# Mamba layer and mixture of experts on one Trainium2 core: another order of loading, another place for the factor A, roots on ScalarE, squares summed by TensorE, two more scatters in each step

## The chip, the cores and the metric

One core of one Trainium2 chip runs the whole program, and the metric is the device time of one execution in microseconds (us). Five engines run their own instruction streams and wait for each other through semaphores: TensorE (PE, with its weight loads as PEld), VectorE (DVE), ScalarE (ACT), GpSimd (POOL) and SyncE (SP), which here only issues DMAs.

## The reference, cut to what matters

```python
x = x + layernorm(mamba(layernorm(x)))      # 16 batches of 256 rows, 256 columns
x = x + layernorm(moe(layernorm(x)))        # 64 experts, 6 of them for each row

# mamba(x)
z, xBC, dt = split(x @ in_proj_w.T)         # 512, 768 and 8 columns
dt  = softplus(dt + dt_bias); A = -exp(A_log); dA = dt * A
xBC = silu(conv(xBC, 4 taps) + conv_b)      # gives x_ssm (8 heads of 64), B, C (128 states)
Y   = sum over earlier rows s of (C_l . B_s) * exp(cumsum(dA)_l - cumsum(dA)_s) * dt_s * x_s
yg  = (Y + x_ssm * D) * silu(z)
out = (yg * rsqrt(mean(yg * yg) + eps) * norm_w) @ out_proj_w.T

# moe(x), every row goes to 6 slots of a buffer with 768 rows for each expert
w, e = top_k(softmax(x @ gate_w.T), 6)
y[row] += w * (silu(buf[e] @ w_gate.T) * (buf[e] @ w_up.T)) @ w_down.T
y += silu(x @ sh_gate.T) * (x @ sh_up.T) @ sh_down.T      # the shared expert
```

## The kernel before

**Phase A** runs the mamba layer, the routing and the scatter of the rows to the experts' buffers. Its loop `for n in range(21): mamba(n)` stands in the program of every engine; step n works on batch n (norm, transposition, first projection), batch n-1 (projections, convolution, decays), n-2 (the product within the sequence), n-3 (output projection, residual), n-4 (the second norm and the router's scores) and n-5 (the choice of experts and their slots). `batch(n, lag)` gives the batch or nothing. The order of the work is written out by hand for each engine, and `need(engine, name, b)` waits until the work called name is done for batch b. Every batch has one PSUM bank use after another (`bank[0]` to `bank[7]`), so many of the waits are for a bank to be read.

What the change touches, by engine:

- SP loads batch 0 of x, six small tensors with the output weights `wo`, the input weights `win`, the other 15 batches of x, and the shared expert's `wsu` and `wsd`. Then it clears the buffer `x_rows` by 64 DMAs of 768 rows each (L380) and the two result buffers `y_rows` (L383).
- POOL first makes the constants (L485 to L524; `const_pool` counts them), then in every step the roots for the norms by a power of -1/2 (L555 for the first norm, L578 for the second, L562 for the output's), the gate `yg` (L568, L571), the sum of squares over the four blocks `sq` to `sqs` (L584, L587), the product `M0` for half of the heads (L595) and the indirect DMAs that scatter rows to `x_rows` (L539). A batch has 12 of these scatters. `sent(n)` counts how many have been issued by the end of step n: `PACE` = 10 in a step from step `LATE` + 1 = 8 on, 12 in a step from step 16 on. `scatter_slots(n, place)` spreads them over five places of the step, two at each and the rest at the last. What is left after step 20 follows at once: 192 - 140 = 52. The first scatter waits for all 64 clears.
- PE waits at its start for the constants of POOL and DVE, for `win` and for the small loads. In a step it multiplies `sqs` by a column of ones (two products, L818), makes the running sums of dA with the triangle `tri` (L866 to L868 transposed, L878 and L879 straight), and spreads them with `pick` over the heads (L699).
- DVE starts with the negative A (L1301) and the scaling of `wo` by `normw` (L1303), and only then takes the moments of batch 0. In a step it multiplies dt by A (L1444), splits the transposed running sum into three bf16 parts (L1479 to L1483), forms the biases of the exponentials (L1372), runs the convolution's taps (L1337), multiplies `M` by the scores (L1405, L1414) and plans the slots (L1462 to L1506).
- ACT runs the exponentials and silu's and loads its function tables for them (L1171, L1207).

**The shared expert** is done by PE for one batch at a time, 24 + 12 matmuls (`shared_up`, `shared_down`), with two products on DVE (`shared_hid`) and silu and copy on ACT. Batches 0 to 5 are done inside steps 17 to 20 (`SIDE`). Batches 6 to `EARLY` - 1 = 12 follow right after step 20, ahead of `phase_a_over`, which waits for the last scatter. The rest, 13 to 15, comes after the experts.

**Phase B** runs the 64 experts on rows loaded from `x_rows`. **The last phase** adds up for each batch the experts' result, the shared expert, the norm and the residual; `units_at(i)` says ahead of which batch i a batch of the shared expert is taken by ACT and DVE.

```python
L528  steady, drain = min(n, NB - 1) - LATE, max(0, n - NB + 1)
L529  return max(0, min(PACE * steady + 12 * drain, 12 * NB))
...
L323  return [u for u in range(EARLY, NB + 1) if max(0, 3 * (u - EARLY) - 5) == i]
```

Of the kernel before, what the change touches and what calls it, by code (L numbers as in the profile page):

```python
# [60 lines left out]
LATE = 7  # L61
PACE = 10
# [3 lines left out]
EARLY = 13  # L66
# [11 lines left out]
                a_cum_ps=1, a_cumT_ps=1, a_dec0_ps=1, a_dec1_ps=1, a_dec2_ps=1, a_dec3_ps=1, a_dec4_ps=1,  # L78
                a_dec5_ps=1, a_xs0_ps=1, a_y0_ps=1, a_out0_ps=1, a_xs1_ps=1, a_y1_ps=1, a_out1_ps=1, a_ms_ps=1,
                a_hT_ps=1, a_lg_ps=1, a_pos_ps=1),  # L80
    scalar=dict(a_xT=1, a_tap0=2, a_tap1=2, a_tap2=2, a_hi=1, a_Gm=1, a_exp0=2, a_exp1=2, a_exp2=2, a_exp3=2,
                a_exp4=4, a_exp5=4, a_xs0=1, a_xs1=1, a_sp=3, a_ldt=1, a_xn=2, a_hx=2, a_sq=1, a_hT=1, a_e64=3,
                a_BC=1, a_zs0=1, a_zs1=1, a_x=1),
    vector=dict(a_conv0=6, a_conv1=6, a_conv2=6, a_dtx=1, a_dA=2, a_bias=1, a_parts=3, a_MA=1, a_MC=1, a_yd0=2,
                a_yd1=2, a_o1=4, a_o2=2, a_x1=2, a_hm=6, a_nm=6, a_lg=1, a_top=6, a_plA=4, a_plB=9),
    gpsimd=dict(a_nr=2, a_br=2, a_hr=2, a_yg0=1, a_yg1=1, a_MB=1, a_sqs=2),
# [12 lines left out]
def build(nc, T):  # L99
    ctx = ExitStack()  # L100
    with ctx:
# [11 lines left out]
        ld_x0, ld_x1, ld_w, ld_small, ld_c = (sem("ld_" + n) for n in "x0 x1 w small c".split())  # L113
# [58 lines left out]
        a_nm, a_nb, h_nm, h_nb = (sa(n, [P, TPB]) for n in "a_nm a_nb h_nm h_nb".split())  # L172
# [3 lines left out]
        dtx, dta, dte, dtl, dt = (sa(n, [P, TPB, NH]) for n in "dtx dta dte dtl dt".split())  # L176
# [3 lines left out]
        dA3 = [sa(f"dA3{i}", [P, TPB, 3, LANE]) for i in range(2)]  # L180
        pick = sa("pick", [3 * LANE, NH, P], BF16)
        parts = sa("parts", [3 * LANE, SEQ], BF16)
        parts_r = sa("parts_r", [3 * LANE, SEQ])
# [5 lines left out]
        sqs = sa("sqs", [P, SEQ])  # L189
# [174 lines left out]
        def _(sp):  # L364
            sp.dma_start(x_all[:, 0:TPB * DM].rearrange("p (t d) -> p t d", d=DM),
                         T["x"][0:SEQ].rearrange("(t p) d -> p t d", p=P)).then_inc(ld_x0, 16)
            sp.dma_start(hpar[:], T["hpar"][None, :, :].to_broadcast([P, 3, NH])).then_inc(ld_small, 16)
            sp.dma_start(convp[:], T["convp"]).then_inc(ld_small, 16)
# [4 lines left out]
            sp.dma_start(win[:], T["win"]).then_inc(ld_w, 16)  # L373
            sp.dma_start(x_all[:, TPB * DM:].rearrange("p (t d) -> p t d", d=DM),
                         T["x"][SEQ:].rearrange("(t p) d -> p t d", p=P)).then_inc(ld_x1, 16)
            sp.dma_start(wsu[:], T["wsu"]).then_inc(ld_c, 16)
            sp.dma_start(wsd[:], T["wsd"]).then_inc(ld_c, 16)
            sp.wait_ge(const_pool, 2)
            for e in range(NE):
                sp.dma_start(x_rows[1 + e * CAP:1 + (e + 1) * CAP].rearrange("(p j) c -> p j c", p=P), blank  # L380
                             ).then_inc(st_x, 16)
# [294 lines left out]
        def _(pe):  # L676
# [255 lines left out]
            for n in range(21):  # L932
                mamba(n)
# [723 lines left out]
```

## Time and profile before

| | us |
|---|---|
| three runs | 1185.93, 1186.1, 1192.44; median 1186.1 |
| the profiled execution's own time | 1180.47 |
| its span, first to last instruction | 1178.8 |
| busy: PE / PEld / DVE / ACT / POOL | 1047.4 / 798.5 / 642.7 / 552.7 / 771.5 |

Steps 1 to 20 of phase A take the time from about 24 to 487 us, the rest of the scatters and of the shared expert's early batches goes to 556, the experts to 1101, and the last phase to the end at 1178.8. In the profile's rows, times are us from the start of the span; a tile's name stands as out<-in, and a bracket shows how long the engine sat idle before the instruction and who released it.

### The profile page before, as it was taken

The page shows a single profiled execution, that of the slowest core. Times are in us where ns is not written, and L with a number is a line of the kernel's source. Part 1 is how long each engine was busy: PE and PEld are TensorE (multiplying, and loading weights), DVE is VectorE, ACT ScalarE, POOL GpSimd, SP SyncE. Part 2 cuts the span into 40 slices and gives each one's busy share as a digit, 9 for nine tenths or more (in the row PEclk, how much of TensorE's full clock was granted, in tenths as well). Part 3 has the DMA queues.
Part 4 walks back from the last instruction along what each step waited for, and adds up shares of the span by engine and source line. Part 5 has one row for each costly group of instructions (what it writes and reads, how often), then busy time and mean ns, then how long its engine had stood idle before and what let it go on. Part 6 is the DMA issues. An engine that isn't in the chain of part 4 may idle for free.

```text
span 1178.8 us, 22321 instructions
## 1 busy us (share of the span) xinstructions
PE 1047.4 (89%) x5681; PEld 798.5 (68%) x5698; DVE 642.7 (55%) x1829; ACT 552.7 (47%) x1196; POOL 771.5 (65%) x698
## 2 busy tenths in 40 slices
PE   4899999999999789994999999999998999999820
PEld 3788888887878677784667666667575667666620
DVE  2789999999999843211333344333333343343287
ACT  2888888878878634321232333233232233333132
POOL 4244446888888787775263877665565685776576
PEclk9999999999999898997999999999999999999875
DMA  9999999411112123333586999898797999997555
GB/s 330 414 414 414 415 412 326 163 68 68 69 62 74 68 90 118 129 129 136 148 178 167 204 217 228 186 218 192 163 207 159 203 215 211 196 213 151 98 185 195
DMA packets 136419, 230.86 MB, mean 196 GB/s; under 512 B 14880, under 2 KB 113312, under 8 KB 136224
## 3 DMA queue, kind: packets, MB, share of 16 engines
q1 hardware_dynamic: 94528, 168.88, 42.7%
q0 software_dynamic: 41824, 61.21, 26.3%
q8 instruction: 28, 0.46, 0.2%
q14 instruction: 39, 0.32, 0.1%
HBM read 91.58 MB, written 138.44 MB: 195 GB/s over the span
## 4 chain that ended last, share of the span: by engine, by line
PE 46%; issue 2%; DVE 2%; POOL 2%; ACT 1%; DMA 1%; DVEq 0%; ACTq 0%; POOLq 0%; SPq 0%
PE bank L680 28%; PE bank L972 8%; PE bank L977 6%; PE bank L683 5%; POOL x_rows L539 1%; POOL c_rs L666 1%; ACT cn L1281 0%; DVE c_st L1313 0%; DVE cacc L1594 0%; DVE fin L1603 0%; DMA xg<-x_rows 0%; DMA x_rows<-hx,slot_i 0%; DVE c_nm L1321 0%; DMA out<-fin 0%; DVE xgT L1536 0%
## 5 line engine op out<-in xcount | busy, mean ns | idle before, releaser
L623 POOL DMA_INDIRECT y_rows<-eo,rowid x220 | 341.0, 1550 | 205.2 <-issue 98.1
L680 PE MATMUL bank<-xgT,we_all 128*128 128x384 f32 (+1 forms) x1104 | 300.1, 427 | 4.0 <-DVE xgT L1536 2.6
L680 PEld LDWEIGHTS bank<-xgT,we_all 128*128 128x128 f32 x1104 | 177.6, 189 | 94.1 <-issue 8.1
L539 POOL DMA_INDIRECT x_rows<-hx,slot_i x192 | 199.9, 1041 | 58.6 <-issue 53.9
L680 PE MATMUL bank<-xT,win 128*128 128x256 f32 x640 | 151.4, 384 | 0.0
L1545 DVE TENSOR_TENSOR hid<-sg,bank 128x512 f32<-128x512 f32 x64 | 44.0, 688 | 176.1 <-PE bank L680 176.1
L680 PEld LDWEIGHTS bank<-xT,win 128*128 128x128 f32 x640 | 118.3, 193 | 14.3
L1337 DVE SCALAR_TENSOR_TENSOR acc<-bank,convp,acc 128x253 f32<-128x253 f32 (+2 forms) x288 | 116.1, 472 | 5.7 <-ACT acc L1108 5.6
L1256 ACT ACTIVATE eo<-bank,wrow 128x256 f32<-128x256 f32 x128 | 53.6, 470 | 135.8 <-PE bank L977 121.4
L972 PE MATMUL bank<-we_all,hid 128*128 128x256 f32 x440 | 106.7, 382 | 2.1 <-DVE eo L1566 2.1
L972 PEld LDWEIGHTS bank<-we_all,hid 128*128 128x128 f32 x440 | 84.1, 191 | 28.4 <-issue 2.5
L1249 ACT ACTIVATE sg<-bank 48x512 f32<-48x512 f32 x64 | 37.8, 590 | 127.1 <-PE bank L680 127.1
L680 PE MATMUL bank<-hT_all,wsu 128*128 128x256 f32 (+1 forms) x384 | 87.2, 385 | 2.0 <-issue 2.0
L1247 ACT ACTIVATE sg<-bank 128x512 f32<-128x512 f32 x64 | 38.2, 597 | 95.4 <-PE bank L680 95.4
L680 PEld LDWEIGHTS bank<-hT_all,wsu 128*128 128x128 f32 (+1 forms) x384 | 70.7, 185 | 16.1 <-issue 2.4
L683 PE MATMUL bank<-ident,xg 128*128 128x128 f32 x440 | 64.3, 287 | 13.8 <-DMA xg<-x_rows 12.7
L977 PE MATMUL bank<-we,hid 64*128 64x256 f32 x440 | 72.8, 409 | 0.0
L683 PEld LDWEIGHTS bank<-ident,xg 128*128 128x128 f32 x440 | 48.8, 145 | 35.1 <-issue 20.4
L595 POOL TENSOR_TENSOR M<-M,Gm 128x1024 f32<-128x1024 f32 x16 | 39.6, 2475 | 42.4 <-ACT M L1073 42.3
L1536 DVE COPY xgT<-bank 128x512 f32<-128x512 f32 x64 | 44.3, 692 | 41.0 <-issue 18.7
L1566 DVE TENSOR_SCALAR eo<-bank,wrow 128x256 f32<-128x256 f32 x64 | 30.7, 480 | 62.4 <-issue 54.0
L1355 DVE TENSOR_TENSOR s_hd<-s_sg,bank 128x512 f32<-128x512 f32 x16 | 11.0, 687 | 95.6 <-PE bank L680 50.6
(199 smaller groups left out, 1812.9 us busy)
## 6 DMA issues: line engine op xcount, KB each, us to landing
x_rows<-we_all SPq DMA_DIRECT2D x64, 963.0 KB, 24.7
xg<-x_rows SPq DMA_DIRECT2D x64, 481.5 KB, 3.9
we_all<-in_we SPq DMA_DIRECT2D x64, 368.0 KB, 4.3
y_rows<-we_all SPq DMA_DIRECT2D x2, 4864.0 KB, 46.2
we_all<-in_we SPq DMA_DIRECT2D x64, 128.0 KB
yb<-y_rows SPq DMA_DIRECT2D x32, 256.0 KB, 3.1
we<-in_we SPq DMA_DIRECT2D x128, 48.0 KB
xg<-x_rows SPq DMA_DIRECT2D x28, 160.5 KB, 4.1
```

The source lines that it names most:

```text
L539: pool.indirect_dma_start(x_rows, bass.IndirectOffsetOnAxis(ap=slot_i[f % HRING][:, k:k + 1], axis=0), hx[f % HRING][:, k // TOPK, :], Non ...
L595: pool.tensor_tensor(M0[:, NH // 2:, :], M0[:, NH // 2:, :], Gm[:, None, 0:SEQ].to_broadcast([P, NH // 2, SEQ]), ALU.mult).then_inc(S["a_M ...
L623: pool.indirect_dma_start(y_rows[par], bass.IndirectOffsetOnAxis(ap=idx[:, j:j + 1], axis=0), src[:, j, :], None, bounds_check=YROWS - 1, ...
L680: return nc.tensor.matmul(out, lhsT, rhs, start=first, stop=last)
L683: return nc.tensor.transpose(out, in_, ident[:])
L972: return nc.tensor.matmul(bank[5 + j // 2][:, bass.ts(j % 2, DM)], hd[:, 0, bass.ts(j, P)], we[par][:, KD * GW:], start=j % 2 == 0, stop=F ...
L977: return nc.tensor.matmul(bank[5 + j // 2][:, bass.ts(j % 2, DM)], hd[at, 1, bass.ts(j, P)], we1[par][at, :], start=False, stop=True, skip ...
L1247: f(sg[par][:, 0, :], bank[2][:], ACT.Silu).then_inc(S["e_silu"], 1)
L1256: f(eo[d[2] % EO][:, j, :], bank[5][:, bass.ts(j, DM)], ACT.Copy, scale=wrow[d[2]][:, j:j + 1]).then_inc(S["e_eoa"], 1)
L1337: v.scalar_tensor_tensor(out=acc[:, k, s:], in0=src[:, k % 2 * SEQ:(k % 2 + 1) * SEQ - s], scalar=convp[:, k, KW - 1 - s:KW - s], in1=acc[ ...
L1536: v.tensor_copy(xgT[t[2] % 2][:, 1, :], bank[1][:]).then_inc(S["e_xTv"], 1)
L1545: v.tensor_tensor(hid[par][:, 0, :], sg[par][:, 0, :], bank[3][:], ALU.mult).then_inc(S["e_hid"], 1)
```

## The change

It does several things at once. SP loads batch 0, `win`, the parameters, batch 1, the other weights and then 14 batches; the shared expert's weights go behind the clears. `x_rows` is cleared in two parts, the first 512 rows of all experts and then their last 256; the first scatter waits for the first part only, and the scatter of batch 2 for the second. The constants that step 0 doesn't need are waited for at step 1. The running sum is taken of dt instead of dA, and A is multiplied in behind it, by ACT (in the copy to `parts`), by DVE (in the splitting and in the bias, one instruction more). The two roots of the norms become a logarithm and an exponential on ACT; POOL keeps the multiplications. POOL's two additions of squares go away, and PE takes the squares of the four blocks by eight products. Twelve scatters are issued in a step from step 7 on (`LATE` 6, `PACE` 12), which leaves 24 behind step 20, and `EARLY` is 10, so that six batches of the shared expert come after the experts instead of three.

```diff
-LATE = 7
-PACE = 10
+LATE = 6
+PACE = 12
-EARLY = 13
+EARLY = 10
...
             sp.dma_start(x_all[:, 0:TPB * DM].rearrange("p (t d) -> p t d", d=DM),
                          T["x"][0:SEQ].rearrange("(t p) d -> p t d", p=P)).then_inc(ld_x0, 16)
+            sp.dma_start(win[:], T["win"]).then_inc(ld_w, 16)
...
+            sp.wait_ge(const_pool, 3)
+            for at, j0, j1, done in ((0, 0, WIDE, st_x), (WR, WIDE, CAPT, st_far)):
+                for e in range(NE):
+                    first = 1 + e * CAP + at
+                    sp.dma_start(x_rows[first:first + (j1 - j0) * P].rearrange("(p j) c -> p j c", p=P),
+                                 blank[:, j0:j1]).then_inc(done, 16)
...
+            sp.dma_start(wsu[:], T["wsu"]).then_inc(ld_c, 16)
+            sp.dma_start(wsd[:], T["wsd"]).then_inc(ld_c, 16)
             sp.wait_ge(st_x, NE * 16)
+            sp.wait_ge(st_far, NE * 16)
...
+            def first_factors(b):
+                need(pool, "a_nr", b)
+                pool.tensor_tensor(a_nb[:], a_nm[:], a_rs[:], ALU.mult).then_inc(S["a_nb"], 1)
...
                 if q == 0:
                     pool.wait_ge(st_x, NE * 16)
+                if q == WR // SEQ * 12:
+                    pool.wait_ge(st_far, NE * 16)
...
-                    need(pool, "a_nm", b)
-                    pool.tensor_tensor(a_rs[:], a_ve[:], neghalf[:], ALU.pow).then_inc(S["a_nr"], 1)
...
                 scatter_slots(n, 2)
+                scatter_slots(n, 3)
...
-                    pool.tensor_tensor(h_rst[:], h_ve[:], neghalf[:], ALU.pow).then_inc(S["a_hr"], 1)
...
-                    pool.tensor_tensor(sq[:, 0:2, :].rearrange("p k l -> p (k l)"), sq[:, 0:2, :].rearrange("p k l -> p (k l)"),
-                                       sq[:, 2:4, :].rearrange("p k l -> p (k l)"), ALU.add).then_inc(S["a_sqs"], 1)
-                    pool.tensor_tensor(sqs[:], sq[:, 0, :], sq[:, 1, :], ALU.add).then_inc(S["a_sqs"], 1)
-                scatter_slots(n, 3)
...
-            pe.wait_ge(const_pool, 7)
+            pe.wait_ge(const_pool, 4)
             pe.wait_ge(ld_w, 16)
-            pe.wait_ge(ld_small, 96)
-            pe.wait_ge(const_dve, 1 + XT)
...
                     for t in range(TPB):
-                        last = mm(bank[5][:, t:t + 1], sqs[:, bass.ts(t, P)], ones[:, 0:1])
+                        for k in range(XT):
+                            last = mm(bank[5][:, t:t + 1], sq[:, k, bass.ts(t, P)], ones[:, 0:1], k == 0, k == XT - 1)
...
+                if n == 1:
+                    pe.wait_ge(const_pool, 9)
+                    pe.wait_ge(ld_small, 64)
+                    pe.wait_ge(const_dve, 2 + XT)
                 mamba(n)
...
+                    f(a_ln[:], a_ve[:], ACT.Ln).then_inc(S["a_nr"], 1)
+                    f(a_rs[:], a_ln[:], ACT.Exp, scale=-0.5).then_inc(S["a_nr"], 1)
...
-                    f(parts[0:PR], bank[6][0:PR, 0:SEQ], ACT.Copy).then_inc(S["a_hi"], 1)
+                    f(parts[0:PR], bank[6][0:PR, 0:SEQ], ACT.Copy, scale=negT[0:PR]).then_inc(S["a_hi"], 1)
...
+                    f(h_ln[:], h_ve[:], ACT.Ln).then_inc(S["a_hr"], 1)
+                    f(h_rst[:], h_ln[:], ACT.Exp, scale=-0.5).then_inc(S["a_hr"], 1)
...
-                    v.tensor_tensor(bias[:].rearrange("p t h -> p (t h)"), ldt[b % 2][:].rearrange("p t h -> p (t h)"),
-                                    bank[3][:, 0:TPB * NH], ALU.subtract).then_inc(S["a_bias"], 1)
+                    sums, scaled = (bank[3][:, i * TPB * NH:(i + 1) * TPB * NH].rearrange("p (t h) -> p t h", t=TPB) for i in range(2))
+                    v.tensor_tensor(scaled, sums, negA[:, None, :].to_broadcast([P, TPB, NH]), ALU.mult).then_inc(S["a_bias"], 1)
+                    need(dve, "a_bias", b, 1)
+                    v.tensor_tensor(bias[:], ldt[b % 2][:], scaled, ALU.subtract).then_inc(S["a_bias"], 1)
...
-                    v.scalar_tensor_tensor(out=dt[:], in0=dtx[:], scalar=0.0, in1=dtl[:], op0=ALU.max, op1=ALU.add
-                                           ).then_inc(S["a_dA"], 1)
-                    need(dve, "a_dA", b, 1)
-                    v.tensor_tensor(dA3[b % 2][:, :, :, 0:NH], dt[:, :, None, :].to_broadcast([P, TPB, 3, NH]),
-                                    negA[:, None, None, :].to_broadcast([P, TPB, 3, NH]), ALU.mult).then_inc(S["a_dA"], 1)
+                    for t in range(TPB):
+                        v.scalar_tensor_tensor(out=dt3[b % 2][:, t, :, 0:NH], in0=dtx[:, t, None, :].to_broadcast([P, 3, NH]),
+                                               scalar=0.0, in1=dtl[:, t, None, :].to_broadcast([P, 3, NH]),
+                                               op0=ALU.max, op1=ALU.add).then_inc(S["a_dt3"], 1)
...
-                    v.tensor_tensor(cnt16[:], cnt16[:], chosen[:, 0, :], ALU.add).then_inc(S["a_plA"], 1)
                     need(dve, "a_plA", b, 1)
                     v.tensor_tensor(slots[:], slot, valid[:], ALU.mult).then_inc(S["a_plA"], 1)
-                    need(dve, "a_plA", b, 2)
+                    v.tensor_tensor(cnt16[:], cnt16[:], chosen[:, 0, :], ALU.add).then_inc(S["a_plA"], 1)
+                    need(dve, "a_plA", b, 3)
                     v.tensor_tensor(cnt16[:], cnt16[:], chosen[:, 1, :], ALU.add).then_inc(S["a_plA"], 1)
...
-                    v.tensor_tensor(parts_r[mid], bank[6][mid, 0:SEQ], parts[mid], ALU.subtract).then_inc(S["a_parts"], 1)
+                    v.scalar_tensor_tensor(out=bank[6][mid, SEQ:], in0=bank[6][mid, 0:SEQ], scalar=negT[mid], in1=parts[mid],
+                                           op0=ALU.mult, op1=ALU.subtract).then_inc(S["a_parts"], 1)
```

## Rows read from the trace of the kernel before

**Rows 1.** Stretches: length, busy per engine, PE's granted clock, DMA share, GB/s

```profile
99.80:122.90 23.10, 23.04 (x164) 19.83 (x164) 21.16 (x62) 20.56 (x50) 10.91 (x12) 1.00 1.01 414
221.70:246.10 24.40, 23.27 (x166) 19.97 (x166) 22.59 (x74) 20.47 (x49) 21.18 (x22) 1.00 0.20 72
344.70:370.80 26.10, 23.69 (x166) 20.05 (x166) 25.48 (x78) 20.47 (x50) 22.64 (x23) 1.00 0.18 64
1119.00:1173.40 54.40, 9.20 (x42) 7.20 (x40) 46.77 (x129) 19.40 (x36) 41.84 (x63) 0.64 0.63 205
```

**Rows 2.** Timeline of ACT: the copy of xT in steps 4 and 15

```profile
99.77 0.58 ACT L1194 ACTIVATE xT<-bank 128x512 f32<-128x512 f32 x1
...
370.77 0.58 ACT L1194 ACTIVATE xT<-bank 128x512 f32<-128x512 f32 x1
```

**Rows 3.** Timeline of PE, from step 18 to the first expert

```profile
442.50 5.49 PE L680 MATMUL bank<-wsd,s_hd 128*128 128x256 f32 x12 [2.73 <-DVE s_hd L1358]
...
508.17 5.34 PE L680 MATMUL bank<-hT_all,wsu 128*128 128x256 f32 x24
...
515.94 5.34 PE L680 MATMUL bank<-hT_all,wsu 128*128 128x256 f32 x24
...
556.06 1.54 PE L683 MATMUL bank<-ident,xg 128*128 128x128 f32 x6 [12.66 <-DMA xg<-x_rows]
```

**Rows 4.** Timeline of POOL: step 17, and the last scatter

```profile
410.54 2.36 POOL L595 TENSOR_TENSOR M<-M,Gm 128x1024 f32<-128x1024 f32 x1
...
420.10 1.27 POOL L571 TENSOR_TENSOR yg<-yg,zs 128x512 f32<-128x512 f32 x1
...
549.65 0.97 POOL L539 DMA_INDIRECT x_rows<-hx,slot_i  x1 [0.30 <-issue]
```

**Rows 5.** Timelines of DVE and PE at the start, and two loads (KB, us to landing)

```profile
11.97 0.17 DVE L1301 TENSOR_SCALAR negA<-expA 128x8 f32<-128x8 f32 x1 [11.85 <-POOL base L523]
...
16.99 1.09 PE L683 MATMUL bank<-ident,xn 128*128 128x128 f32 x4 [16.99 <-ACT xn L1167]
...
win<-in_win SPq DMA_DIRECT2D x1, 1288.0 KB, 6.7
...
x_all<-in_x SPq DMA_DIRECT2D x1, 256.0 KB, 2.7
```

**Rows 6.** Timeline of PE in step 10, and sqs's weight loads and products (ns min/median/max)

```profile
222.81 1.00 PE L680 MATMUL bank<-wg,hT_all 128*128 128x64 f32 x8
223.65 0.61 PE L683 MATMUL bank<-ident,xbc 128*128 128x128 f32 x4
...
235.75 0.50 PE L680 MATMUL bank<-ones,sqs 128*128 128x1 f32 x4
236.12 0.27 PE L680 MATMUL bank<-chosen,tri_strict 128*128 128x256 bf16 x1
...
L680 PEld LDWEIGHTS bank<-ones,sqs x64: 190/191/192, 67.9 to 436.9; 128*128 128x128 f32 x64
L680 PE MATMUL bank<-ones,sqs x64: 167/250/250, 68.1 to 436.9; 128*128 128x1 f32 x64
```

**Rows 7.** Timeline of POOL in step 10

```profile
224.75 1.27 POOL L584 TENSOR_TENSOR sq<-sq 128x512 f32<-128x512 f32 x1
...
238.09 0.74 POOL L555 TENSOR_TENSOR a_rs<-a_ve,neghalf 128x2 f32<-128x2 f32 x1
```

**Rows 8.** Lines of DVE and POOL: ns min/median/max, first and last start

```profile
L1506 DVE TENSOR_TENSOR hx<-ec,r x16: 293/818/1351, 128.3 to 486.5; 128x128 f32<-128x128 f32 x16
...
L539 POOL DMA_INDIRECT x_rows<-hx,slot_i x192: 967/973/2076, 185.7 to 549.7; - x192
```

**Rows 9.** Timeline of DVE: a wait in step 10, two products after the experts

```profile
243.02 0.88 DVE L1455 SCALAR_TENSOR_TENSOR x_all<-bank,b_rst,x_all 128x256 f32<-128x256 f32 x2 [0.96 <-POOL c_all L564]
...
1125.37 0.69 DVE L1355 TENSOR_TENSOR s_hd<-s_sg,bank 128x512 f32<-128x512 f32 x1 [4.32 <-PE bank L680]
1125.97 0.41 DVE L1358 TENSOR_TENSOR s_hd<-s_sg,bank 96x256 f32<-96x256 f32 x1
```

More of the change, by code:

```diff
@@ L552, in mamba @@
                 b = batch(n, 0)
-                if b is not None:
-                    need(pool, "a_nm", b)
-                    pool.tensor_tensor(a_rs[:], a_ve[:], neghalf[:], ALU.pow).then_inc(S["a_nr"], 1)
-                    need(pool, "a_nr", b, 1)
-                    pool.tensor_tensor(a_nb[:], a_nm[:], a_rs[:], ALU.mult).then_inc(S["a_nr"], 1)
+                if b:
+                    first_factors(b)
                 scatter_slots(n, 1)
@@ L822, in mamba @@
                     need(pe, "a_top", b)
+                    need(pe, "a_plA", b - 1)
                     need(pe, "a_exp5", b + 3)
@@ L863, in mamba @@
                     need(pe, "a_yd1", b - 1)
-                    need(pe, "a_dA", b)
-                    sums = [dA3[b % 2][:, t].rearrange("p r l -> p (r l)")[:, 0:PR] for t in range(TPB)]
+                    need(pe, "a_dt3", b)
+                    sums = [dt3[b % 2][:, t].rearrange("p r l -> p (r l)")[:, 0:PR] for t in range(TPB)]
                     mm(bank[6][0:PR, 0:P], sums[0], tri[:])
@@ L884, in mamba @@
                     mm(bank[1][:, SEQ:SEQ + P], B[:, CB, P:2 * P], B[:, CC, P:2 * P]).then_inc(S["a_G_ps"], 1)
+                    need(pe, "a_plA", b - 4, 2)
+                    cum = bank[3][:, 0:TPB * NH].rearrange("p (t h) -> p t h", t=TPB)
+                    mm(cum, tri[:], dt3[b % 2][:, :, 0, 0:NH], True, False)
+                    mm(cum[:, 1, :], ones[:], dt3[b % 2][:, 0, 0, 0:NH], False, True).then_inc(S["a_cum_ps"], 1)
                 b = batch(n, 4)
@@ L1146, in mamba @@
                     last_tap(2, bank[2], "a_tap2")
+                b = batch(n, 0)
+                if b is not None:
+                    need(act, "a_nm", b)
+                    f(a_ln[:], a_ve[:], ACT.Ln).then_inc(S["a_nr"], 1)
+                    need(act, "a_nr", b, 1)
+                    f(a_rs[:], a_ln[:], ACT.Exp, scale=-0.5).then_inc(S["a_nr"], 1)
                 b = batch(n, 5)
@@ L1207, in mamba @@
                     act.preload_act_table_set("natural_log_exp_and_others")
-                    f(ldt[b % 2][:], dt[:], ACT.Ln, bias=tiny[:]).then_inc(S["a_ldt"], 1)
+                    f(ldt[b % 2][:], dt3[b % 2][:, :, 0, 0:NH], ACT.Ln, bias=tiny[:]).then_inc(S["a_ldt"], 1)
+                b = batch(n, 3)
+                if b is not None:
+                    need(act, "a_hm", b)
+                    f(h_ln[:], h_ve[:], ACT.Ln).then_inc(S["a_hr"], 1)
+                    need(act, "a_hr", b, 1)
+                    f(h_rst[:], h_ln[:], ACT.Exp, scale=-0.5).then_inc(S["a_hr"], 1)
+                b = batch(n, 1)
+                if b is not None:
                     need(act, "a_xs1_ps", b)
@@ L1642 @@
         normw=np.ascontiguousarray(g["attn_norm_w"].reshape(XT, P).T),
+        alogT=np.concatenate([np.pad(g["attn_A_log"], (0, LANE - NH)) for _ in range(3)])[:, None],
         hpar=np.stack([g["attn_dt_bias"], g["attn_A_log"], g["attn_D"]]),
```

141 lines of the change are left out of this document (69 added, 72 removed).

## Prediction, made before the changed kernel ran

> **What bounds the kernel now.** I read the windows first, cut so that four of them are single steps or one stage. In step 5, without scatters, PE is busy 23.04 of 23.10 us: that is PE's own work in a full step. In step 10 it is 23.27 of 24.40, in step 15 23.69 of 26.10, and DVE rises to 25.48 there [rows 1]. So PE sets the early steps, and POOL and DVE add 1 to 3 us to the later ones. From xT's copy in step 4 to that in step 15 are 271.0 us, eleven steps of 24.64 [rows 2]. Then I followed PE from there on. It ends the shared expert's batch 12 12.66 us ahead of the first expert, so at 543.40, and the transposition at 556.06 waits for rows that are loaded from x_rows [rows 3]. They can't be loaded before the last scatter, whose issue ends at 550.62 after an unbroken row of scatters, 1.27 to 1.28 us apart [rows 4]. The path from phase A to the experts is POOL's queue, with PE only 12.7 us behind it. Batch 15's slots were planned at 486.5 [rows 8], so nothing but the queue holds the last scatters.
>
> **The change part by part.** *Scatters and EARLY.* 52 scatters stood behind step 20, now 24. From the last yg product of step 17, which ended at 421.37 [rows 4], POOL ran 96 scatters; now there are 8 + 36 + 24 = 68, that is 87.0 us at 1.28, and with the root of the output norm and the small products (about 2.4) 89.4. Batch 15's planning, 65 us behind that point, doesn't hold them: its twelve come last, some 74 us behind it. From the last scatter's end to the expert's first transposition are 5.4 us (556.06 less 550.62) [rows 3, 4]. PE has three batches of the shared expert less there, 7.77 us each by the distance of their first matmuls [rows 3], 23.3 in all.
>
> *POOL's and DVE's steps.* POOL loses two additions of squares (1.27 and some 0.7), and two roots of some 0.74 to 0.9 [rows 7], about 3.9 us with the gaps, and gains two scatters, 2.56. Since its rows in step 10 touch each other, its round of 24.4 falls to about 23. DVE gets one small instruction with a wait (some 0.25) and slower splitting (0.1 to 0.2). It loses collisions: its product for hx takes 0.293 us at best and 1.351 at worst [rows 8], and in step 10 it runs just while POOL adds the squares, started at 224.75 [rows 7]. It also waits 0.96 for POOL's root there [rows 9]. These gains cover the additions.
>
> The row shows that a scatter takes 0.973 in the median and 2.076 at worst [rows 8]; the long ones lie beside DVE's products of M. The Trainium skill, "SBUF — State Buffer", section "Who interferes with whom", says that DVE instructions with two SBUF inputs exclude GpSimd instructions that read SBUF for their whole length, but that tensor_tensor leaves descriptor writing alone, which it marks as inferred. By its exclusion the two new products for dt3 can still stand behind yg; by its exception two more scatters could cost no more than 2.56, where the row allows 4.7.
>
> *Eight products on PE.* A product by one column is recorded as two passes: two were four instructions, eight are sixteen, so twelve more in a step. Bounds: four of them took 235.75 to 236.12, so 92 ns each; the eight products of 64 columns that change weights every time took 222.81 to 223.65, so 105 ns [rows 6]. A long run is nearer to the second: 1.25 us a step. That lies on the path where PE is the bound, and it is: 23.1 to 23.3 plus 1.25 is 24.35 to 24.5. Steps 3 and 4 get 1.25 each, +2.5. Steps 5 to 15 take 24.5 each, 269.5 against 271.0, so -1.5: PE's new work fills what it waited before. Sum +1, bounds -1 (24.35) and +9 (25.2, if DVE keeps some collisions).
>
> *The start.* DVE sat 11.85 us for POOL's constants, and from there to PE's first work at 16.99 were 5.0 [rows 5], of which some 1.3 scaled wo, which now comes at step 1. Batch 0 lands 2.7 us after an issue at about 0.8, the weights took 6.7 behind the others [rows 5] and now go second, issued at about 1.3: not later than 8.0. So x at 3.5 plus 3.7 gives 7.2, and with the weights about 8: -9 us. Bounds -10.5 (the weights earlier) and -6 (POOL's constants at about 13, then A and the scaling of wo, hold step 1). Batches 2 to 15 are needed from step 2 on, well behind their 3.7 MB.
>
> *Queues that something is moved past.* The two loads of the shared expert go behind 128 clears on SP; they are first used at step 17, some 200 us later, and cost nothing. The clears become 128 shorter DMAs of the same 63 MB; DMA is full to about 190 us anyway (414 GB/s) [rows 1]. The first scatter before came at 185.7, in step 8 [rows 8]; now it is wanted a step and the start's 9 us earlier, at about 152, and waits for two thirds of the bytes, which are there at about 130. Batch 2's wait for the last third comes two steps later, at about 200, when the clears have ended. ACT gets four instructions of some 0.25 us and has 4 us idle in a step [rows 1]; behind its new waits stand xn and the copy of xs, and DVE's moments for them are done long before. Behind PE's wait for the previous plan nothing waits anew.
>
> *Step 17 and the drain.* POOL's product M0 in step 17 starts at 410.54 [rows 4] behind two additions, two roots' work and ten scatters in pieces; about 3 us of that leave, -3 (bounds 0 and -4), and PE's matmuls behind it follow. At 442.50 PE waits 2.73 for a product that stands on DVE behind the residual, which waits for a root queued behind scatters; that root comes 2.6 us sooner, and PE's next twelve matmuls (5.49 against about 2.76) need not run slowly. Against it stand 1.25 for the last eight products and a function table more for ACT's root in step 18, some 1.3: -3 (bounds 0 and -5).
>
> *The sum up to the experts.* POOL: 421.37 - 9 + 1 - 3 + 89.4 + 5.4 = 505.2. PE: 543.40 - 9 + 1 - 3 - 3 - 23.3 = 506.1, and the copy that frees its banks 0.6. The later counts, 506.7: 49.4 us earlier than 556.06. What was one gate is now two of nearly the same time, so more scatters in a step would give nothing further.
>
> *Behind it.* PE comes to the experts without a pause of 12.7 us, and the first ones run at the high clock: about -2.5 (bounds 0 and -4). In the last phase DVE is busy 46.77 of 54.4 us, PE 9.20 [rows 1]. Three more batches of the shared expert cost DVE two products each, 0.69 and 0.41 [rows 9], 3 us in all; PE's 23.3 lie in its idle time. +3, bounds +2.5 and +8.
>
> Sum: -49.4 - 2.5 + 3 = -48.9. The profiled execution took 1180.47, its span 1178.8; that gives 1131.6. The median of the runs shown is 5.6 above it, 1186.1; I forecast **1137** for the median.
>
> **The rivals.** *Ports (A).* DVE and POOL still collide, and with twelve scatters POOL's products fall on DVE's M1 as in step 15. For it: DVE's 25.48 of 26.10 there [rows 1]. Against it: the two additions that made half of it are gone. At 25.5 for steps 5 to 15 instead of 24.5 it adds 11: 1148. The exclusion named above is the page's word for it; it would make the dt3 products wait about 1.1 in each step.
>
> *The end is not covered (B).* PE's granted clock is 0.64 there on average [rows 1]; if batches 10 to 15 come late at low clock, DVE's sums wait, and three batches cost their 23.3 instead of 3: 1157. Against it: one of them stands ahead of every third batch only, 9 us apart.
>
> *The products' full price (C), slower than before.* If sixteen loads and products in a row follow one another unhidden, each costs 0.191 + 0.250 [rows 6], twelve 5.3 us a step, 4.05 more than counted, in 16 steps +65: 1202. It decides the sign from 0.36 us for each on. Against it: the four of today take 0.37 together [rows 6].
>
> *Better (D).* The weights land at 6, the steps stay at 24.35 and the drain gains its 5: 1128 or below.
>
> **How the numbers follow.** Forecast 0.62 (own range 1128 to 1145), A 0.20, B 0.08, C 0.04, D 0.06. The range 1122 to 1160 takes in A and B and the bounds of the steps, the start and the end, and a spread of some us between runs (1185.93 to 1192.44); it leaves out C and parts of B and D. One per cent, 12 us, is what a measurement tells from no change here: only C ends slower, 0.04, and 0.02 of B's worst ends within it; faster by over 1% is 0.94.
>
> **What would show it.** PE's first matmul at 7 to 9 us; the four short instructions of the squares sixteen, 1.6 to 1.7 us long; steps 5 to 15 at 24.4 to 24.6 with PE's idle time near 0; the last scatter at about 500, and PE in its last shared batch up to the same time, with a wait below 3 us ahead of the first expert; the last phase 3 us longer. Wrong it would be by steps of 25 us or more with DVE full, by a wait of PE at the first expert still over 10, or by gaps on DVE at the end that PE releases.

## The result: 1151.4 us, 34.6 less than before, and one stall of 18.9 that the prediction did not have

The changed kernel took 1151.4 us in the median (1150.65 to 1152.24, four runs), the kernel before beside it 1186.0 (1183.11 to 1192.44): a ratio of 0.970, 95% interval 0.966 to 0.974. The profiled execution took 1150.65, its span was 1148.9 against 1178.8. The forecast was 1137 and a span 48.9 shorter; it became 29.9 shorter.

I read ACT's timeline first, the copy of xT, which stands once in each step and so dates them [rows 2]. Of the changed kernel, steps 4, 8, 9 and 15:

```profile
91.55 0.58 ACT L1203 ACTIVATE xT<-bank 128x512 f32<-128x512 f32 x1
...
189.37 0.58 ACT L1203 ACTIVATE xT<-bank 128x512 f32<-128x512 f32 x1
...
232.67 0.58 ACT L1203 ACTIVATE xT<-bank 128x512 f32<-128x512 f32 x1
...
379.39 0.58 ACT L1203 ACTIVATE xT<-bank 128x512 f32<-128x512 f32 x1
```

From step 4 to 8 are 97.82 us, four steps of 24.45; from step 9 to 15 are 146.72, six of 24.45; the step between takes 43.30. So ten of eleven steps are what was forecast (24.5), and one is 18.85 too long. PE's waits between 89 and 380 us (total, times, longest) are these two, and no more:

```profile
PE bank L684 <- ACT xn L1176: 15.3, 1, 15.3
PE bank L684 <- ACT zs L1185: 1.4, 1, 1.4
```

ACT's xn waits for POOL's a_nb, and POOL's timeline says why that came late:

```profile
198.97 2.39 POOL L596 TENSOR_TENSOR M<-M,Gm 128x1024 f32<-128x1024 f32 x1
221.62 1.01 POOL L553 DMA_INDIRECT x_rows<-hx,slot_i  x1 [20.26 <-DMA x_rows<-we_all]
222.93 0.97 POOL L553 DMA_INDIRECT x_rows<-hx,slot_i  x1 [0.30 <-issue]
223.92 0.21 POOL L493 TENSOR_TENSOR a_nb<-a_nm,a_rs 128x2 f32<-128x2 f32 x1
```

The first scatter of batch 2 stands 20.26 us for the second part of the clears, and a_nb, on which the next batch's norm hangs, is queued two scatters behind it. The windows (columns as in [rows 1]) show the rest of the machine meanwhile, and what the DMA engines did:

```profile
100.00:120.00 20.00, 20.00 (x148) 17.62 (x147) 17.99 (x55) 16.71 (x41) 5.93 (x6) 1.00 1.02 390
135.00:150.00 15.00, 15.00 (x117) 13.26 (x114) 12.97 (x56) 12.10 (x29) 3.87 (x4) 1.00 1.04 308
160.00:180.00 20.00, 20.00 (x144) 17.74 (x138) 18.29 (x61) 17.17 (x46) 15.63 (x14) 1.00 1.04 298
200.00:220.00 20.00, 10.00 (x76) 8.25 (x75) 11.25 (x26) 4.60 (x17) 1.36 (x1) 0.84 1.00 321
240.00:260.00 20.00, 20.00 (x146) 17.56 (x144) 19.18 (x52) 16.87 (x40) 16.72 (x15) 1.00 0.90 291
```

PE is busy 20.00 of 20.00 in every full stretch but the one around the stall. The last column is the reading that matters: 414 GB/s before [rows 1], now 390 while the near rows are cleared and 308 from 131 us on, where the far rows begin, with the DMA engines as full as ever (the column before it). The DMA issues (KB each, us to landing):

```profile
x_rows<-we_all SPq DMA_DIRECT2D x64, 642.0 KB, 19.3
x_rows<-we_all SPq DMA_DIRECT2D x64, 321.0 KB
```

The end of the stall looks different. The far rows are 8192 pieces of 2568 bytes; the clears of `y_rows`, next in SP's queue, have pieces of 1024 bytes. From 212 to 220 us the trace shows:

```profile
DMA packets 2646, 2.83 MB, mean 354 GB/s; under 512 B 14, under 2 KB 2558, under 8 KB 2646
```

Only the 88 packets that are not under 2 KB are far rows. So 99 of 100 far pieces had started by 212, and from 213.1 to 220.3 never more than two are under way at a time, some 24 GB/s, about a sixteenth of 414: the last 7 us of the wait are for one of the 16 DMA engines, which still works on its share while the others are clearing `y_rows`. That it is a single engine is an estimate from this rate. The kernel before has the same tail ahead of its first scatter, from 177.1 to 184.2 us.

The other gates, on PE (answering to [rows 3, 5, 6]):

```profile
7.26 1.09 PE L684 MATMUL bank<-ident,xn 128*128 128x128 f32 x4 [7.26 <-DMA win<-in_win]
...
368.85 1.84 PE L681 MATMUL bank<-ones,sq 128*128 128x1 f32 x16
370.55 0.27 PE L681 MATMUL bank<-chosen,tri_strict 128*128 128x256 bf16 x1
...
442.18 1.77 PE L681 MATMUL bank<-wg,hT_all 128*128 128x64 f32 x8 [0.73 <-issue]
444.01 5.40 PE L681 MATMUL bank<-wsd,s_hd 128*128 128x256 f32 x12
...
518.52 2.86 PE L681 MATMUL bank<-wsd,s_hd 128*128 128x256 f32 x12 [1.10 <-DVE s_hd L1373]
523.48 0.88 PE L684 MATMUL bank<-ident,xg 128*128 128x128 f32 x6 [2.09 <-issue]
527.21 3.41 PE L681 MATMUL bank<-xgT,we_all 128*128 128x384 f32 x5
```

and on POOL (answering to [rows 4]):

```profile
424.35 1.27 POOL L582 TENSOR_TENSOR yg<-yg,zs 128x512 f32<-128x512 f32 x1
...
514.11 0.97 POOL L553 DMA_INDIRECT x_rows<-hx,slot_i  x1 [0.31 <-issue]
```

The wait of 12.66 us ahead of the first expert [rows 3] is gone: PE ends its last early batch at 521.38 and starts the expert 2.1 later. From these rows, the difference of the spans in parts: the start -9.7 (7.26 against 16.99), steps 1 to 4 +1.5, steps 5 to 15 -2.0 without the stall, the stall +18.85, from there to the end of yg in step 17 -4.4, from there to the first expert -36.8, the experts -0.9, the last phase +3.5. The sum is -29.9, and without the stall -48.8.

### The profile page after: what moved, and what is told of

Read it like the earlier page. It is cut to its first block, busy times and chain, and to the rows that moved or that the text cites. A ratio compares the mean times of both kernels' runs of the same rounds, so it can differ in the third digit from the quotient of the medians.

```text
span 1148.9 us, 22794 instructions
## 1 busy us (share of the span) xinstructions
PE 1067.2 (93%) x5889; PEld 818.9 (71%) x5890; DVE 633.5 (55%) x1846; ACT 566.5 (49%) x1263; POOL 712.7 (62%) x634
## 4 chain that ended last, share of the span: by engine, by line
PE 68%; SPq 16%; DVE 4%; issue 4%; POOL 3%; DMA 2%; ACT 2%; DVEq 0%; POOLq 0%; ACTq 0%
PE bank L681 47%; SPq L382 16%; PE bank L977 8%; PE bank L684 6%; PE bank L982 6%; DMA x_rows<-we_all 1%; POOL x_rows L553 1%; PE bank L698 1%; DVE c_st L1328 1%; POOL c_rs L667 0%; PE bank L703 0%; DVE cacc L1625 0%; DVE fin L1634 0%; DVE acc L1352 0%; DMA yb<-y_rows 0%
## 5 line engine op out<-in xcount | busy, mean ns | idle before, releaser
L684 PEld LDWEIGHTS bank<-ident,xg 128*128 128x128 f32 x440 | 48.3, 144 | 24.7 <-issue 24.5
L681 PE MATMUL bank<-wsd,s_hd 128*128 128x256 f32 (+1 forms) x192 | 50.1, 415 | 13.7 <-DVE s_hd L1373 13.7
L982 PEld LDWEIGHTS bank<-we,hid 64*128 64x128 f32 x440 | 44.1, 188 | 24.8 <-issue 21.6
## 6 DMA issues: line engine op xcount, KB each, us to landing
xg<-x_rows SPq DMA_DIRECT2D x64, 481.5 KB
```

What stands on the lines that cost most here:

```text
L681: return nc.tensor.matmul(out, lhsT, rhs, start=first, stop=last)
L684: return nc.tensor.transpose(out, in_, ident[:])
L982: return nc.tensor.matmul(bank[5 + j // 2][:, bass.ts(j % 2, DM)], hd[at, 1, bass.ts(j, P)], we1[par][at, :], start=False, stop=True, skip ...
```

## The experiments

**The theories.** T: the length of the pieces sets the DMA rate. Before, a partition's piece was six rows (7704 bytes), now it is four (5136) and then two (2568). R1: it is the number of DMAs, 128 instead of 64, each with a fixed cost. R2: it is the scatters, which now run beside the clears. All diffs are against the changed kernel unless said otherwise.

**1. Far rows in longer pieces.**

```diff
-for at, j0, j1, done in ((0, 0, WIDE, st_x), (WR, WIDE, CAPT, st_far)):
+for at, rows, parts_n, done in ((0, WR, P, st_x), (WR, CAP - WR, P // 2, st_far)):
-    ... x_rows[...].rearrange("(p j) c -> p j c", p=P), blank[:, j0:j1]
+    ... x_rows[...].rearrange("(p j) c -> p j c", p=parts_n), blank[0:parts_n, 0:WIDE]
```

> The far parts are cleared from 64 partitions in pieces of four rows (5136 bytes) instead of from 128 partitions in pieces of two (2568 bytes); still 128 DMAs of the same bytes. Theory T (the length of the pieces sets the rate): the far clears go at 380 to 400 GB/s as the near ones did instead of some 300, their 21 MB end near 195 us, before the scatter of batch 2 wants them at about 201, the 20 us stall of POOL falls to 0 to 3, and the time is 1132 to 1137. Rival R1 (the number of DMAs): 128 DMAs as before, the rate stays near 300, the stall stays near 20 and the time within 5 of 1151. Rival R2 (the scatters that run beside them slow the clears): the rate falls to about 300 from 151 us on whatever the pieces, the far clears end at 205 to 215, and the time is 1138 to 1148.

Measured: 1172.7 us, ratio to before 0.990 (0.987 to 0.992). None of the three. The window of the far part, and the scatter of batch 2:

```profile
135.00:150.00 15.00, 15.00 (x114) 13.25 (x109) 13.26 (x55) 12.26 (x29) 4.22 (x4) 1.00 0.96 209
```
```profile
243.33 1.00 POOL L553 DMA_INDIRECT x_rows<-hx,slot_i  x1 [42.34 <-DMA x_rows<-we_all]
```

The rate fell to 209 GB/s, half of 414, and the stall doubled to 42. Taking 64 partitions instead of 128 costs more than any piece length could.

**2. Halves of the partitions, pieces as before the change.**

```diff
+for half_at, done in ((0, st_x), (1, st_far)):
+    for e in range(NE):
+        first = 1 + e * CAP + half_at * (CAP // 2)
+        sp.dma_start(x_rows[first:first + CAP // 2].rearrange("(p j) c -> p j c", p=P // 2),
+                     blank[half_at * (P // 2):(half_at + 1) * (P // 2)]).then_inc(done, 16)
...
-                if q == WR // SEQ * 12:
+                if q == 12:
```

> Each expert's 768 rows are cleared by two DMAs of 64 partitions with pieces of six rows (7704 bytes), first all the first halves (384 rows), then all the second ones; batch 0's scatters wait for the first halves, batch 1's for the second. 128 DMAs again, but with the pieces of the kernel before. T: 410 to 415 GB/s until the scatters begin, all clears end at 175 to 185, batch 1's first scatter wants them at about 176, so a stall of 0 to 8 us and a time of 1132 to 1141. R1: the rate is that of the changed kernel, 300 to 390, the clears end near 220 and batch 1 stalls about 44: some 1176. R2: 415 to 151 us, then some 300, the end at 190, a stall of 14: 1146.

Measured: 1286.0 us (ratio 1.087, 1.080 to 1.093), again none of them; the two waits of POOL are 21.9 and 134.6 us.

```profile
100.00:120.00 20.00, 20.00 (x148) 17.61 (x147) 18.00 (x57) 16.70 (x39) 5.52 (x7) 1.00 0.98 208
```

With the same pieces as before the change the rate is 208 from partitions 0 to 63, and later, from 240 to 320 us, 205 to 207 from partitions 64 to 127, while the DMA engines are 0.98 busy. So it is the 64 partitions, at two piece lengths and at both halves. The Trainium skill, "SBUF — State Buffer", section "Door 1: The DMA port swizzle", says that partitions 0 to 63 reach only 8 of 16 DMA ports and gives about 218 GB/s for them; the 208 and 209 here agree. These two runs say nothing on T, R1 or R2.

**3 and 4. Undivided clears, in long and in short pieces.** One DMA an expert, and the first scatter waits for all.

```diff
+for e in range(NE):                                            # run 3
+    sp.dma_start(x_rows[1 + e * CAP:1 + (e + 1) * CAP].rearrange("(p j) c -> p j c", p=P), blank).then_inc(st_x, 16)
+for e in range(NE):                                            # run 4
+    sp.dma_start(x_rows[1 + e * CAP:1 + (e + 1) * CAP].rearrange("(a p j) c -> p a j c", p=P, j=2),
+                 blank.rearrange("p (a j) c -> p a j c", j=2)).then_inc(st_x, 16)
```

> The clears are undivided as before the change: 64 DMAs of 128 pieces of 7704 bytes, and the first scatter waits for all of them; all else as changed. All theories: 410 to 415 GB/s, the clears end at 176 to 182, the first scatter, wanted at 151, stalls 25 to 31 us in step 7, and the time is 1132.5 plus that, 1155 to 1164: that says what the division bought. It is the base for the next run.

> As the undivided clears, 64 DMAs, but each DMA lays its rows down in pieces of two (2568 bytes), three for each partition. No scatter runs until all clears are done. T: the rate is near 300 GB/s from the first clear on, 63 MB take 210 us, they end at 225 to 235, the first scatter stalls 75 to 85 us: 1205 to 1220. R1 and R2: the number of DMAs is 64 and no scatter runs beside them, so 400 to 415 GB/s and a time as with the undivided clears, 1155 to 1164.

Measured: 1157.0 and 1173.8 us (one run each). Window and first scatter of the long pieces:

```profile
100.00:120.00 20.00, 20.00 (x148) 17.61 (x147) 18.01 (x58) 16.70 (x39) 5.48 (x7) 1.00 1.01 414
```
```profile
181.92 1.22 POOL L548 DMA_INDIRECT x_rows<-hx,slot_i  x1 [31.36 <-DMA x_rows<-we_all]
```

and of the short ones:

```profile
100.00:120.00 20.00, 20.00 (x148) 17.62 (x147) 18.00 (x54) 16.71 (x41) 5.97 (x6) 1.00 1.04 376
```
```profile
195.46 1.22 POOL L548 DMA_INDIRECT x_rows<-hx,slot_i  x1 [44.20 <-DMA x_rows<-we_all]
```

Pieces a third as long cost 38 of 414 GB/s and move the first scatter back by 13.5 us. T as the whole cause is refuted: it needed 300. R1 and R2 are refuted as the whole cause too, since 64 DMAs without a scatter beside them also lose. The division itself bought little in the form it had: 1157.0 without it, 1151.4 with it.

**5. Fewer, larger DMAs for the far rows, the same pieces.**

```diff
+every = x_rows[1:1 + NE * CAP].rearrange("(e r) c -> e r c", r=CAP)
+    for e in range(0, NE, g):                                  # g = 4 for the far part
+        sp.dma_start(every[e:e + g, at:at + (j1 - j0) * P].rearrange("e (p j) c -> p e (j c)", p=P),
+                     blank[:, j0:j1].rearrange("p j c -> p (j c)")[:, None, :].to_broadcast([P, g, (j1 - j0) * ROW])
+                     ).then_inc(done, 16)
```

> Only the far clears change: one DMA clears the far rows of four experts, so 16 DMAs of 1284 KB instead of 64 of 321 KB; pieces (2568 bytes), partitions (128) and bytes stay. The rate so far: 64 DMAs of 963 KB, 415 GB/s in pieces of 7704 bytes and 380 in pieces of 2568; 64 DMAs of 642 KB, 390; 64 of 321 KB, 305 from 130 us on, 20 us ahead of the first scatter. New theory R1 (each DMA costs its 16 engines a fixed time, about 0.19 us by these three rates, beside some 14 ns for each piece): the far rate is 375 to 390, the far clears end at 185 to 196, batch 2's scatter doesn't stand, and the time is 1130 to 1136. The old theory T (pieces alone): 305 as before, a stall of 20, 1149 to 1154. R2 (scatters): a fall at 151 us, not ahead of it, an end at 200 to 215, 1132 to 1146.

Measured: 1142.2 us (one run).

```profile
135.00:150.00 15.00, 14.94 (x112) 13.29 (x110) 13.29 (x55) 12.27 (x30) 4.30 (x4) 1.00 1.04 363
160.00:180.00 20.00, 19.94 (x141) 17.81 (x137) 18.30 (x61) 16.98 (x47) 16.04 (x15) 1.00 1.04 321
```
```profile
211.73 1.01 POOL L554 DMA_INDIRECT x_rows<-hx,slot_i  x1 [10.75 <-DMA x_rows<-we_all]
```

With nothing changed but 16 DMAs of 1284 KB for 64 of 321, the rate ahead of the first scatter rises from 308 to 363. So fewer and larger DMAs bring back 55 of the 106 GB/s that were lost, the larger part, as R1 has it. That each DMA costs a fixed time is not shown: in the trace the pieces themselves take longer, 137 ns on average from 131 to 151 us in the changed kernel and 116 in run 5.

The end at 211.7 was not what R1 expected (185 to 196), and the time lies in R2's range: behind 151 us, beside the scatters, the rate is 321. The scatters have a share of their own in it. Twelve of them move 12 x 128 rows x 1284 bytes = 1.97 MB in a step of 24.45 us, 81 GB/s. The rows of the two queues (packets, MB, share of 16 engines; q1 has SP's DMAs, q0 the scatters) from 160 to 180 us show it, first of the changed kernel, then of run 5:

```profile
q1 hardware_dynamic: 1876, 4.28, 74.5%
q0 software_dynamic: 484, 1.65, 28.7%
```
```profile
q1 hardware_dynamic: 1916, 4.77, 75.7%
q0 software_dynamic: 481, 1.63, 27.4%
```

The clears get 214 GB/s beside the scatters where they had 308 alone, and in run 5 239 where they had 363; the scatters move 82. In the changed kernel 6.2 of the 21.0 MB of far rows went from 131 to 151 us and 11.0 from there to 200. When POOL began to stand at 201.4, and issued no more scatters, some 1100 of the 8192 pieces had not started; at 212 it was 90, and the one engine's tail took the rest. At 308 throughout, without scatters, the bytes would have been through at about 199, and with the same tail the last piece at about 206: a stall of some 5 instead of 20 us. That sum is an estimate from these rows; no run here had the far clears without scatters beside them.

**6. Near rows two experts at a time as well.** As run 5, with g = 2 for the near part.

> As the last, and one DMA clears the near rows of two experts (32 DMAs of 1284 KB in pieces of 5136 bytes). R1: 405 to 415 GB/s in the near part, which ends at about 125, the far part ends at 178 to 190, no stall of POOL at either wait, and the time is 1130 to 1136, the changed kernel less its 18.9. T: near part at 390 as before and far at 305, a stall of 15 to 20, 1147 to 1152. A third outcome, against both: the stall goes and the time doesn't fall by it, because scatters or loads behind it come late (1138 to 1146).

Measured: 1133.5 us (1132.87 to 1134.85), ratio 0.957 (0.951 to 0.963), 17.9 below the changed kernel.

```profile
100.00:120.00 20.00, 20.00 (x149) 17.59 (x148) 18.05 (x54) 16.70 (x40) 5.98 (x6) 1.00 1.02 406
135.00:150.00 15.00, 14.94 (x117) 13.21 (x115) 12.98 (x56) 11.95 (x28) 3.73 (x4) 1.00 1.04 352
```
```profile
206.04 1.01 POOL L554 DMA_INDIRECT x_rows<-hx,slot_i  x1 [4.54 <-DMA x_rows<-we_all]
```
```profile
506.58 0.87 PE L685 MATMUL bank<-ident,xg 128*128 128x128 f32 x6 [2.07 <-issue]
```

The near part goes at 406 instead of 390 and the far part starts earlier; POOL still stands 4.54 us, of which 1.70 arrive in the steps (xT from 189.52 to 215.67, 26.15 less 24.45). The time lies in R1's range, though the wait that R1 had at nothing is still there, and it is the tail: 99 of 100 far pieces had started by 193.3 us, and the last ended at 204.3. Nothing else was touched, and the time fell by 17.9 where the long step became 17.15 shorter: all but 1.7 of the 18.85 us are shown to be the clears'. The experts start at 506.58; the prediction had 506.7.

**7. The squares back on POOL**, in the kernel of run 6: its two additions return, and PE multiplies sqs by two products.

> The last kernel with POOL's two additions of the squares back and two products on PE instead of eight. Theory of the prediction (PE is the bound at 24.45 us a step by the eight products, and POOL with twelve scatters and the additions would be at 25 to 26): steps 3 to 6 become 1.2 shorter, steps 8 to 15 0.5 to 1.5 longer, POOL's queue up to the last scatter 2 to 4 longer: 1136 to 1150 where the last one gives 1132. Rival (the roots on ACT alone had relieved POOL enough, and the eight products are a pure cost): steps of 23.2 to 23.6 throughout, 1117 to 1126.

Measured: 1140.7 us (1140.42 to 1140.9), in the expected range, but not for the expected reason. Steps without scatters take 23.54 and steps with twelve 24.83, against 24.45: that is +0.38, not +0.5 to 1.5. The earlier steps being faster, batch 2's scatter comes earlier to the same clears and waits longer (4.54 in run 6):

```profile
206.85 1.01 POOL L555 DMA_INDIRECT x_rows<-hx,slot_i  x1 [7.92 <-DMA x_rows<-we_all]
```

That step is 9.1 us longer than its neighbours instead of 1.70, 7.4 us more, where the kernel lost 7.2. By this sum the two kernels would be equal without the wait, and once the roots are on ACT it would make no difference whether PE or POOL sums the squares; no run without the wait was made. The rival (pure cost) and my reason (clear gain) were both too strong.

**8. EARLY 9**, in the kernel of run 6.

> The kernel with grouped clears and EARLY 9: one more batch of the shared expert goes behind the experts. Theory (PE is the gate to the experts, POOL's last scatter some 3 us ahead of it): the experts start 2 to 5 us earlier, with POOL the gate, and the last phase is 1 longer: 1128 to 1132, 1 to 4 below the same kernel with EARLY 10. Rival (both gates are equal by then, or the end is no longer covered): 0 to 4 above it.

Measured: 1134.4 us (1133.55 to 1134.53), not to be told from run 6, and in the rival's range (0 to 4 above it).

```profile
504.39 1.54 PE L685 MATMUL bank<-ident,xg 128*128 128x128 f32 x6 [6.60 <-DMA xg<-x_rows]
```

PE is free 6.7 us earlier (497.79 against 504.51), but the experts start only 2.2 earlier, behind a wait of 6.6 for rows, and the end takes that back: the two gates lie within some 2 us of each other, as the sum had them.

**9, 11 and 12. Parts alone, in the kernel before.** Scatters: `PACE` 10 to 12, `EARLY` 13 to 10. Squares: the eight products, POOL's additions out. Run 12 is both.

> The kernel before with PACE 12 and EARLY 10 alone: two more scatters in each of steps 8 to 15, 36 instead of 52 left, three batches of the shared expert behind the experts. Theory (POOL is full in the steps with scatters, so what it issues there it pays there): steps 8 to 15 become 2 to 2.6 longer, some 18 in all, POOL's queue behind step 17 20 shorter, the experts start within 5 of where they did, the last phase is 3 longer: 1184 to 1194. Rival (POOL has room in those steps, 17 of 20 us busy): the steps grow by 1 at most and the gate moves up by 10 to 15: 1172 to 1180.

> The kernel before with the squares summed by eight products on PE instead of two additions on POOL and two products; all else as before. Theory (eight products cost 1.3 us of PE a step where PE is the bound, and take 2 us of POOL and its collisions off where POOL and DVE are): steps 3 to 7 1.2 longer, steps 10 to 15 at 24.4 to 24.6 instead of up to 26, POOL's queue behind step 17 2 to 4 shorter: 1180 to 1188. Rivals: the collisions stay, 1188 to 1196; or PE hides the products beside its waits, 1170 to 1179.

> Both of these edits in the kernel before, with the roots still on POOL and the old start and clears. Theory: POOL's round with twelve scatters and roots but without the additions is 24.8 to 25.3 us, so steps 8 to 15 stay as long as before, the queue behind step 17 is 22 shorter, steps 3 to 7 cost 6, the last phase 3: the experts start 14 to 18 earlier and the time is 1169 to 1177. Rival (the additions are not what fills POOL): steps of 26 to 27, 1180 to 1192.

| in the kernel before | us, ratio (interval) | steps with scatters | first expert (556.06 before) | experts (546.6) |
|---|---|---|---|---|
| 9, scatters | 1207.8, 1.017 (1.014 to 1.019) | 28.4 | 560.57 | 566.5 |
| 11, squares | 1175.9, 0.989 (0.988 to 0.991) | 24.48 | 549.96 | 551.2 |
| 12, both | 1184.3, 0.997 (0.995 to 0.999) | 25.12 | 534.13 | 577.5 |

All three totals missed what was expected of them: run 9 lies 14 above its range, run 12 7 above, in the range of its rival, whose steps of 26 to 27 it doesn't have, and run 11 4 below, in the range of the rival that PE hides the products, though its steps of 24.48 with PE full say that it doesn't. (The stages are of one execution each, in run 12 of one of 1192.3, 8 above its median; the kernel before itself took from 1174.4 to 1192.4 us in its runs.) Up to the first expert the readings are these: scatters alone lose 4.5 us, squares alone gain 6.1, both together gain 21.9. More scatters pay only where POOL has been relieved first. Alone they make steps of 27.9 to 29.2, longer than POOL's own 24.4 plus 2.6. In them PE now waits (18.1 us from 227 to 400) and its granted clock falls to 0.88; which of the two comes first was not separated:

```profile
283.00:312.00 29.00, 25.93 (x162) 22.02 (x164) 24.59 (x74) 20.47 (x49) 24.36 (x25) 0.88 0.21 75
```

The totals of runs 9 and 12, though, hold 20 and 31 us more in the experts, which no edit touches. In run 9 the instruction queue moves 69 packets (39 before) and DVE waits in the experts, for nothing that another engine released, as long as 6.2 us at a time (stretch 560 to 1127; in the experts of the kernel before 18.7 in all and 1.2 at most):

```profile
q14 instruction: 69, 0.57, 0.1%
```
```profile
DVE xgT L1536 <- issue: 44.5, 44, 6.2
```

Five such waits lie 64 to 80 us apart, once or so in a round of eight experts; PE then waits for DVE's hid (12.5 us in all). Its granted clock over the whole stage is 0.98 in run 9, as before, and 0.95 in run 12, where DVE has four such waits. That the code of DVE's loop is loaded again each round is my reading of the two rows, not shown: run 7 has 68 packets, no long waits on DVE and 546.2 us of experts. The Trainium skill, "Runtime: NRT & Kernel Launch", section "Instruction fetch mechanics", says that code is fetched in blocks of 256 instructions and that a jump to a block that is not at hand waits for a DMA; that would fit, and which lengths of program fall into it stays open.

**10. Far rows from all partitions, two experts in one DMA**, in the kernel of run 6.

```diff
+sp.dma_start(every[e:e + 2, WR:].rearrange("e (p j) c -> e p (j c)", p=P // 2),
+             blank[:, 0:WIDE].rearrange("p j c -> p (j c)")).then_inc(st_far, 16)
```

> As the grouped clears, but the far part goes two experts at a time, the first from partitions 0 to 63 and the second from 64 to 127, in pieces of 5136 bytes: 32 DMAs of 642 KB from all 128 partitions. If the 210 GB/s of the two runs with 64 partitions came from reading half of the partitions, and piece and DMA length count beside it, the far rate is that of the changed kernel's near part, 380 to 395 (360 to 375 beside scatters), the far clears end at 190 to 198, POOL doesn't stand, and the time is 1129 to 1133. If the 210 came from the rows per expert that a piece layout of 64 x 4 gives, it stays near 210 and the time is above 1160.

Measured: 1481.5 us (ratio 1.246, 1.244 to 1.249), outside both.

```profile
100.00:120.00 20.00, 20.00 (x148) 17.62 (x147) 18.26 (x54) 16.73 (x39) 5.97 (x6) 1.00 1.02 407
135.00:150.00 15.00, 14.94 (x120) 13.17 (x118) 13.28 (x56) 11.86 (x29) 3.42 (x4) 1.00 0.13 52
```

The DMA engines are 0.13 busy, two of sixteen, and the rate is 52 GB/s, an eighth of 407. In runs 1 and 2 all of them were busy and slow; here fourteen have nothing to do. The target's outermost dimension is the two experts, and everywhere else it was 64 or 128 partitions. The Trainium skill, "DMA: Bandwidth & Descriptors", section "Why a DMA increments its semaphore by 16 and not by 1", says that a DMA is spread over the largest number up to 16 that divides the outermost sizes on both sides, which is 2 here; the 0.13 agrees.

## Why the prediction was right, and where its number was not

**The step that failed** is the one on the queues: "The clears become 128 shorter DMAs of the same 63 MB; DMA is full to about 190 us anyway (414 GB/s)", and behind it "Batch 2's wait for the last third comes two steps later, at about 200, when the clears have ended". The wait came at 201.4, so the step's clock was right; the clears ended at 221. It took the bytes for the work, and had no term for the last engine, whose tail of 7 us is in the kernel before too. The same bytes went at 390 and 308 GB/s in the two shapes that the change gives them, and the scatters took some 82 GB/s of that beside them. Of the 106 GB/s lost in the far part, 38 come with the short pieces alone (run 4), and making the DMAs larger at the same pieces gives 55 back (run 5); the far part of run 5 is still 13 below run 4, and what its stride over four experts or the repeated reading of one place does there was not separated. The two thirds for the first scatter were there in time, as forecast: batch 0's started at 151.4 without a wait. The Trainium skill, "DMA: Bandwidth & Descriptors", section "Bandwidth", advises DMAs of 1 MiB and more, from measurements of loads that GpSimd issues; the 308 at 321 KB against 363 at 1284 KB, of stores that SP issues, speak for it here too, and the prediction should have weighed it there.

**The other terms**, forecast and measured: the start -9 and -9.7 (PE at 7.26, by the weights' landing); steps 1 to 15 +1 and -0.5; eight products 1.25 a step and 1.33, 1.70 us for sixteen instructions (368.85 to 370.55) against 0.37; step 17 -3 and -4.4, beyond its bound of -4; POOL's queue from yg to the last scatter 89.4 and 89.5; the last phase +3 and +3.5. Two small ones were too hopeful: from the shared expert's first matmul in step 17 to its last in step 20 the kernel before took 67.15 and the changed one 66.80 (-3 forecast), where the wait of 2.73 [rows 3] went, but the twelve matmuls behind it took 5.40 again, and the products and two slow neighbours took back the rest; and the experts gained 0.9, not 2.5: there are still two short waits (2.09 and 1.11) at their start, and the granted clock is 0.50, the lower level of 1.2 GHz, from 527.2 to 530.7 us, as it was from 559.6 to 563.0 before. That the waits cause it is my reading. PE became the gate, as written, and without the stall the sum is -48.8 for -48.9; run 6 shows most of it as a time. That the two agree so closely is luck: up to the experts the change gained 51.4 for 49.4, and behind their start it lost 2.6 for 0.5. The start, the place of A and the roots on ACT were not run alone; their terms stand on the rows.

**The rivals.** Ports (A) fell: steps are 24.45, PE is busy all the time, and the scatters' longer row (1.976 at worst, 2.076 before [rows 8]) costs nothing there. The end (B): +3.5, covered. Full price (C): 106 ns for each of the sixteen instructions, where C had 441. That the measured 1151 lies near A's 1148 is an accident, since its mechanism didn't come. A rival was missing: a wait that is divided in two gets two deadlines, and the later one can be the one that is missed.

## What to carry to other kernels

A background transfer has a deadline, not only a volume: put the rate of its new shape against it, less what newly runs beside it, allow for the slowest DMA engine (7 us here), and look at what is queued behind the instruction that waits (here the next batch's norm, two scatters behind). Splitting a transfer so that a consumer can start early should keep all partitions outermost, long pieces and large DMAs; group over another dimension rather than cut each one. Price parts at the gate that they share, not one by one, and compare kernels stage by stage, since a stage that no edit touches moved by 20 and 31 us here, for a reason that stays open.

## What the runs showed of the hardware that was not expected

The rate of writing the same bytes from SBUF to HBM, with no scatter beside it and the queue always full:

| DMAs | pieces, bytes | partitions, outermost | GB/s |
|---|---|---|---|
| 64 of 963 KB | 7704 | 128 | 414 |
| 32 of 1284 KB | 5136 | 128 | 406 |
| 64 of 642 KB | 5136 | 128 | 390 |
| 64 of 963 KB | 2568 | 128 | 376 |
| 16 of 1284 KB | 2568 | 128 | 352 to 363 |
| 64 of 321 KB | 2568 | 128 | 308 |
| 64 of 321 KB or 128 of 481.5 KB | 5136 or 7704 | 64 | 205 to 209 |
| 32 of 642 KB | 5136 | 2 | 52 |

And the experts' stage, with the same code, took 545.7 to 546.6 us in eleven of the fourteen kernels, 551.2 in one, and 566.5 and 577.5 in two, which alone show DVE's unexplained waits of 5 to 6 us ahead of its copy to xgT. And in the eleven kernels that clear from 128 partitions with all 16 engines, the clears ended with a tail of 5 (run 4) to 9 us (runs 5 and 6) in which at most two pieces were under way.
